# Second attention: the last group of heads in two pairs with a bank each, and the third group's output product between them

## The chip, the cores and the metric

One Trainium2 chip, 8 cores. Each core runs the same program on its own share of the rows and writes its own share of the output; no core waits for another inside the kernel. The metric is the device time in microseconds of the slowest core. Engines are called PE (TensorE), DVE (VectorE), ACT (ScalarE), POOL (GpSimd) and SP (SyncE) as in the profile.

## The reference, cut to what matters

Two layers, each an attention and a feed-forward part with residuals. The change touches only the second attention (16 query heads in 4 groups, head size 128, 256 context and 256 own keys, causal on the own keys):

```python
x = x + _L0_xattn_ref(_layernorm(x), ctx_2048, ...)
x = x + _L0_ffn_ref(_layernorm(x), ...)
x = x + _L1_xattn_ref(_layernorm(x), ctx_2048, L1_xattn_wq, ..., L1_xattn_wo, ...)   # changed part
x = x + _L1_ffn_ref(_layernorm(x), ...)

# inside _L1_xattn_ref, after norms and rotary embedding
scores = jnp.einsum('blhd,bmhd->bhlm', q, k_full) * scale + mask
probs = jax.nn.softmax(scores, axis=-1)
out = jnp.einsum('bhlm,bmhd->blhd', probs, v_full)
out = out.reshape(B, L, NUM_HEADS * HEAD_DIM)
return out @ wo
```

## The kernel before, in words

A core owns 128 query rows. Float32 operands are kept as a high and a low bf16 half, and a product of two such operands is three bf16 matmuls (`TERMS`). `second_attention` is one block in which each engine has its own hand-written instruction list; engines meet only through semaphores, so the order of the code of an engine is the order in which it runs. PSUM has 8 banks of 128 x 512 float32, called `bank[0]` to `bank[7]`.

The heads go in groups `u` = 0 to 3 (`KV1` = 4) of `REP1` = 4 heads, the keys in `NKT` = 4 tiles `k` of 128. For one group, the steps are:

- `scores(u, h)` on PE, `peak` and `shift` on DVE, `exps` on ACT: the unnormalised probabilities `E`.
- `spread(u, k)` on PE (L1240): four transposes of `E`, one key tile, into a bank. `high(u, k)` on ACT (L1022) copies the high half into `PTs` (printed as `ropeT` by the trace), `low(u, k)` on DVE (L1110) the low half, and signals `s_plo`.
- `product(u, k)` on PE (L1253): 4 heads x 3 terms = 12 matmuls that accumulate probabilities times values in `bank[6]`, one head in each quarter of the bank. The last one of a key tile signals `s_pv`.
- `weighed(u)` on DVE (L1138): `bank[6]` times the inverse sums into `ON`, signals `s_on`.
- `turn_back(u)` on PE (L1260): four transposes of `ON` back into `bank[6]`, signals `s_oT`.
- `turned_out(u)` on ACT (L1032) copies the high half of `bank[6]` into `OT` (printed as `room`), signals `s_ohi`; `attended(u)` on DVE (L1120) takes the low half and signals `s_olo`.
- `output(u)` on PE (L1273): 4 heads x 3 terms = 12 matmuls with the output weights, accumulating over all groups in `bank[7]`. The last of group 3 signals `s_y`, and DVE copies the sum to `XO` (L1163).

The groups are software-pipelined: in the loop over `u` PE has scores of the next groups and the output product of the group before to do while a group's chain runs. After the loop nothing of a later group is left. There PE runs, in this order: `spread(3, 0)`, `turn_back(2)`, `spread(3, 1..3)`, `output(2)`, the four `product(3, k)`, `turn_back(3)`, `output(3)`. `product(u, 0)` also waits for `s_olo` of the group before, since it overwrites `bank[6]`. `second_ffn` follows behind a barrier of all engines; it begins with a layer norm of `XO` on DVE and ACT and with warm-up matmuls (L85) on PE. ACT loads the table for Sqrt (L79) behind its last copy of the attention, ahead of the barrier. POOL splits late weights (`WB`, `WD`, `WDA`, `WDB`) into halves in the same stretch.

Of the kernel before, what the change touches and what calls it, by code (L numbers as in the profile page):

```python
# [8 lines left out]
ALU = mybir.AluOpType  # L9
# [809 lines left out]
def half(w, part):  # L819

    return w[..., 1 - part]
# [88 lines left out]
def second_attention(p):  # L910
# [3 lines left out]
    with ExitStack() as c:  # L914
# [23 lines left out]
        two = lambda r: r.rearrange("p (g n) -> p g n", g=2)  # L938
        over = lambda r, n: r.rearrange("p (o n) -> p o n", o=1).broadcast_to([P, n, r.shape[-1]])
        Qb = lambda u: bank[4 + u]  # L940
        Sb = lambda h: bank[(1, 2, 3, 0)[h]]

        turned = lambda u, k: bank[(4, 5, 4, 5)[k] if u < KV1 - 1 else (4, 5, 1, 2)[k]]
# [8 lines left out]
        with nc.Block() as block:  # L952
# [30 lines left out]
            def _(act):  # L983
# [46 lines left out]
                def turned_out(u):  # L1030
                    act.wait_ge(s_oT, u + 1)
                    act.activation(OT[:, 0, REP1 * u:REP1 * u + REP1, :], four(bank[6][:, :]), ACT.Copy).then_inc(s_ohi, 1)  # L1032

                for u in range(KV1):
                    high(u, 0)
                    if u >= 1:
                        turned_out(u - 1)
                    for k in range(1, NKT):
                        high(u, k)
                    if u + 1 < KV1:  # L1040
                        exps(u + 1, 2)
                        exps(u + 1, 3)
                    if u + 2 < KV1:
                        exps(u + 2, 0)
                        exps(u + 2, 1)
                turned_out(KV1 - 1)
                bring_table(p, act, ACT.Sqrt)

            @block.vector
            def _(v):  # L1050
# [85 lines left out]
                def weighed(u):  # L1136
                    v.wait_ge(s_pv, NKT * (u + 1))
                    v.tensor_tensor(ON[:, :, :], four(bank[6][:, :]), rs[:, u % 2, :].rearrange("p (h o) -> p h o", o=1).broadcast_to([P, REP1, HD1]),  # L1138
                                    ALU.mult).then_inc(s_on, 1)

                for u in range(KV1):
                    low(u, 0)
                    if u >= 1:
                        attended(u - 1)
                    low(u, 1)
                    if u + 1 < KV1:
                        peak(u + 1, 2)
                        peak(u + 1, 3)
                        shift(u + 1, 1)
                        inverse(u + 1, 0)  # L1150
                    low(u, 2)
                    low(u, 3)
                    if u + 2 < KV1:
                        peak(u + 2, 0)
                    if u + 1 < KV1:
                        inverse(u + 1, 1)
                    if u + 2 < KV1:
                        peak(u + 2, 1)
                        shift(u + 2, 0)
                    weighed(u)  # L1160
                attended(KV1 - 1)
                v.wait_ge(s_y, 1)
                v.tensor_copy(p.XO[:, :], bank[7][:, 0:D]).then_inc(s_dch, 1)  # L1163

# [1 line left out]
            def _(pe):  # L1166
# [90 lines left out]
                def turn_back(u):  # L1257
# [2 lines left out]
                        mm = pe.transpose(bank[6][:, h * P:(h + 1) * P], ON[:, h, :], p.identf[:, :])  # L1260
                    mm.then_inc(s_oT, 1)

                def output(u):
                    pe.wait_ge(s_olo, u + 1)
                    if u == 0:
                        pe.wait_ge(p.split_done, p.HAVE["WO"])
                        pe.wait_ge(s_xq, 2)
                        pe.wait_ge(p.loaded["sel"], 16)
                        for t in range(TB):
                            pe.matmul(bank[7][:, 0:D], p.sel[:, t, :], p.X[:, t, :], start=(t == 0), stop=False)  # L1270
                    for h in range(REP1 * u, REP1 * u + REP1):
                        for i, (x, w) in enumerate(TERMS):
                            mm = pe.matmul(bank[7][:, 0:D], OT[:, x, h, :], half(p.WO[:, h, :, :], w), start=False, stop=(h == H1 - 1 and i == 2))  # L1273
                    if u == KV1 - 1:
                        mm.then_inc(s_y, 1)

                for h in range(REP1):
                    scores(0, h)
# [29 lines left out]
                turn_back(KV1 - 2)  # L1308
                for k in range(1, NKT):
                    spread(KV1 - 1, k)  # L1310
                output(KV1 - 2)
                for k in range(NKT):
                    product(KV1 - 1, k)
                turn_back(KV1 - 1)
                output(KV1 - 1)


def second_ffn(p):
# [403 lines left out]
```

## Time and profile before

| | us |
|---|---|
| median of 3 runs | 211.4 (211.11 to 214.28) |
| profiled execution | 212.01 |
| its span, slowest core (core 7) | 210.2 |
| fastest core of it (core 6) | 206.8 |
| PE busy, of the span | 185.0 (88%) |
| DVE busy | 140.6 (67%) |
| ACT busy | 95.5 (45%) |
| POOL busy | 91.3 (43%) |

The span is from the first to the last instruction of a core; the profiled execution's time is 1.8 us longer, which lies around the span. In the rows below, a time of the timeline is microseconds from the start of the span. A matmul's busy time includes the time until its result has landed, so that matmuls in a row overlap: a run of n of them lasts n - 1 issue intervals and one duration. The granted clock is a share of full speed: 1.00 stands for 2.4 GHz and 0.50 for 1.2 GHz.

### The profile page before, as it was taken

Reading aid. Unit: us, or ns where it says so; the run is one execution under the profiler, and the core shown is the slowest. Engines: PE = TensorE matmul, PEld = TensorE weight load, DVE = VectorE, ACT = ScalarE, POOL = GpSimd, SP = SyncE. Lnnn points to the kernel's source line nnn. Section 1 sums busy time; section 2 is a strip of 40 time slices with the busy share of each in tenths; the row PEclk is TensorE's granted clock in tenths of the full one; section 3 lists DMA queues with packets and bytes.
Section 4 is the critical chain, followed back from the end, with each engine's and each line's share of the span. In section 5 each row is a group of like instructions: output and inputs, shape, how many; then the busy total and the mean of one; then the engine's idle time right before and its main releaser. Section 6 shows DMA issues by size and latency. Waiting matters only on the chain. (4 is left out here: it accounts for less than half of the span.)

```text
span 210.2 us, 3881 instructions; the slowest of 8 cores (206.8 to 210.2 us)
## 1 busy us (share of the span) xinstructions
PE 185.0 (88%) x1518; PEld 132.5 (63%) x1518; DVE 140.6 (67%) x314; ACT 95.5 (45%) x194; POOL 91.3 (43%) x105
## 2 busy tenths in 40 slices
PE   7379789999899788679899988999967999999994
PEld 2158457655455643349694556878754889888872
DVE  4458787875794879647997576847724761856663
ACT  2011479955535630513548557565515374322310
POOL 8996064979200300300069999999950000000000
PEclk9999999999999999579999999999999999999999
DMA  5899999990000000079995000000000000000000
GB/s 113 248 296 308 330 282 323 265 345 28 2 3 0 0 0 3 0 211 270 327 324 194 3 0 0 3 0 0 3 0 2 3 3 0 0 3 2 3 0 25
DMA packets 11608, 20.61 MB, mean 98 GB/s; under 512 B 1732, under 2 KB 7494, under 8 KB 11334
## 3 DMA queue, kind: packets, MB, share of 16 engines
q1 hardware_dynamic: 10374, 19.48, 30.3%
q10 hardware_dynamic: 928, 0.79, 1.4%
q0 software_dynamic: 288, 0.10, 0.5%
q8 instruction: 12, 0.20, 0.4%
q14 instruction: 6, 0.05, 0.1%
HBM read 20.33 MB, written 0.13 MB: 97 GB/s over the span
## 5 line engine op out<-in xcount | busy, mean ns | idle before, releaser
L826 POOL TENSOR_TENSOR kv_room<-kv_room 128x512 bf16<-128x512 f32 x6 | 6.6, 1118 | 47.5 <-DVE kv_room L1086 19.4
L1592 PE MATMUL d<-zm,WB 128*128 128x256 bf16 x168 | 19.3, 273 | 0.3 <-DVE zm L1466 0.3
L463 DVE TENSOR_REDUCE NM<-pair 128x2 bf16<-128x512 f32 (+1 forms) x24 | 15.8, 688 | 5.6 <-PE pair L578 3.5
L1592 PEld LDWEIGHTS d<-zm,WB 128*128 128x128 bf16 x168 | 16.3, 98 | 2.3 <-issue 0.5
L1014 ACT ACTIVATE E<-c,bias,rq 128x512 f32<-128x512 f32 x16 | 12.3, 774 | 4.9 <-DVE bias L1101 4.9
L1110 DVE TENSOR_TENSOR ropeT<-c,ropeT 128x512 bf16<-128x512 f32 x16 | 10.7, 685 | 5.6 <-ACT ropeT L1022 5.6
L826 POOL TENSOR_TENSOR WB<-WB 128x448 bf16<-128x448 f32 x16 | 14.3, 937 | 0.0
L1253 PE MATMUL c<-kv_room,ropeT 128*128 128x128 bf16 x192 | 13.0, 218 | 1.3 <-DVE ropeT L1110 1.2
L1022 ACT ACTIVATE ropeT<-c 128x512 bf16<-128x512 f32 x16 | 9.2, 599 | 9.4 <-PE c L1240 9.4
L1253 PEld LDWEIGHTS c<-kv_room,ropeT 128*128 128x128 bf16 x192 | 11.7, 96 | 2.8 <-DVE ropeT L1110 1.8
L1228 PE MATMUL c<-kv_room,QT 128*128 128x512 bf16 x48 | 13.0, 387 | 0.1
L79 ACT ACT_TABLE_LOAD x8 | 10.3, 1283 | 3.5 <-issue 3.4
L85 PE MATMUL pair<-warm 128*128 128x512 bf16 x31 | 9.4, 451 | 1.3 <-POOL warm L294 1.3
L1096 DVE TENSOR_REDUCE nm<-c 128x1 f32<-128x512 f32 x16 | 10.5, 680 | 0.1
L1607 PE MATMUL d<-WQ,WDA 128*128 128x256 bf16 x84 | 10.3, 272 | 0.0
L826 POOL TENSOR_TENSOR WQ<-WQ 128x4096 bf16<-128x4096 f32 x1 | 7.0, 7017 | 5.0 <-DMA WQ<-WQ_in 5.0
L1240 PE MATMUL c<-identf,E 128*128 128x128 f32 x64 | 9.1, 273 | 0.0
L388 ACT ACTIVATE kv_room<-pair 128x512 f32<-128x512 f32 x15 | 8.0, 619 | 2.5 <-PE pair L602 2.5
L1607 PEld LDWEIGHTS d<-WQ,WDA 128*128 128x128 bf16 x84 | 8.2, 97 | 1.1
L476 DVE CAST Qt<-pair 2x512 bf16<-2x512 f32 x8 | 5.6, 696 | 3.9 <-PE pair L592 3.8
L367 ACT ACTIVATE Qt<-pair,cols 99x512 bf16<-99x512 f32 x8 | 5.6, 708 | 5.1 <-PE pair L534 5.1
L826 POOL TENSOR_TENSOR WO<-WO 128x4096 bf16<-128x4096 f32 x1 | 7.0, 7016 | 1.9 <-DMA WO<-WO_in 1.9
(301 smaller groups left out, 471.6 us busy)
## 6 DMA issues: line engine op xcount, KB each, us to landing
WB<-WB_in SPq DMA_DIRECT2D x1, 3584.0 KB, 16.1
WQ<-WQ_in SPq DMA_DIRECT2D x1, 2048.0 KB, 17.4
WO<-WO_in SPq DMA_DIRECT2D x1, 2048.0 KB, 21.2
WG<-WG_in SPq DMA_DIRECT2D x1, 1792.0 KB, 14.0
WDA<-WDA_in SPq DMA_DIRECT2D x1, 1792.0 KB, 23.9
raw<-w12T_in SPq DMA_DIRECT2D x1, 1408.0 KB, 16.0
WA<-WA_in SPq DMA_DIRECT2D x1, 1024.0 KB, 23.3
WD<-WD_in SPq DMA_DIRECT2D x1, 896.0 KB, 19.7
```

What stands on the lines that cost most here:

```text
L79: act.activation(p.idle[:, :], p.eps[:, 0:1], function)
L85: pe.matmul(out, p.warm[:, 0:P], p.warm[:, :], start=True, stop=True)
L463: v.tensor_reduce(out, src, AX.X, ALU.max, negate=True).then_inc(s_fa, 1)
L826: return g.tensor_tensor(half(words, 1), words_f32(words), half(words, 0), ALU.subtract)
L1014: act.activation(E[:, u % 2, h, :], Sb(h)[:, :], ACT.Exp, bias=bias[:, u % 2, h:h + 1], scale=rq[:, 1, REP1 * u + h:REP1 * u + h + 1], acc ...
L1022: act.activation(PTs[:, i % 4, 0, :], turned(u, k)[:, :], ACT.Copy).then_inc(s_phi, 1)
L1096: ch.add(v.tensor_reduce(nm[:, u % 2, h:h + 1], Sb(h)[:, :], AX.X, ALU.max, negate=True))
L1110: v.tensor_tensor(PTs[:, i % 4, 1, :], turned(u, k)[:, :], PTs[:, i % 4, 0, :], ALU.subtract).then_inc(s_plo, 1)
L1228: pe.matmul(Sb(h)[:, :], half(QT[:, REP1 * u + h, :, :], x), half(p.KT[:, u, :, :], y), start=(i == 0), stop=False)
L1253: mm = pe.matmul(bank[6][:, h * P:(h + 1) * P], PTs[:, i % 4, x, h * P:(h + 1) * P], half(p.V[:, k, u * HD1:(u + 1) * HD1, :], y), start=( ...
L1592: mm = pe.matmul(lora(m, w), half(p.WB[:, w, t, m * P:(m + 1) * P, :], x), zm[:, y, w, t, :], start=(i == 0), stop=(i == 3 * ET1 - 1))
L1607: mm = pe.matmul(ranks(t), half(p.WDA[:, m, t * P:(t + 1) * P, :], x), HW[:, y, m, :], start=(m == 0 and i == 0), stop=(m == MT1 - 1 and i ...
```

## The change

Only the last group (u = 3) is treated differently, and only from its products on. Its four heads are cut into two pairs, r = 0 (heads 0 and 1 of the group) and r = 1 (heads 2 and 3). Pair 0 accumulates in `bank[6]`, pair 1 in `bank[3]`, which held scores earlier and is free by then. Each of `product`, `weighed`, `turn_back`, `turned_out` and `attended` gets a version for a pair. PE now does all products of pair 0, then all of pair 1, then transposes pair 0, does the first half of group 2's output product, transposes pair 1, does the second half, and then both pairs' own output products. `s_pv` is signalled once for a pair in place of once for a key tile.

```diff
--- before.py
+++ after.py
@@ -938,6 +938,8 @@
         two = lambda r: r.rearrange("p (g n) -> p g n", g=2)
         over = lambda r, n: r.rearrange("p (o n) -> p o n", o=1).broadcast_to([P, n, r.shape[-1]])
         Qb = lambda u: bank[4 + u]
+        Ob = lambda r: bank[(6, 3)[r]][:, 0:2 * P]
+        pair = lambda r: slice(H1 - REP1 + 2 * r, H1 - REP1 + 2 * r + 2)
         Sb = lambda h: bank[(1, 2, 3, 0)[h]]
 
         turned = lambda u, k: bank[(4, 5, 4, 5)[k] if u < KV1 - 1 else (4, 5, 1, 2)[k]]
@@ -1031,6 +1033,10 @@
                     act.wait_ge(s_oT, u + 1)
                     act.activation(OT[:, 0, REP1 * u:REP1 * u + REP1, :], four(bank[6][:, :]), ACT.Copy).then_inc(s_ohi, 1)
 
+                def pair_out(r):
+                    act.wait_ge(s_oT, KV1 + r)
+                    act.activation(OT[:, 0, pair(r), :], two(Ob(r)), ACT.Copy).then_inc(s_ohi, 1)
+
                 for u in range(KV1):
                     high(u, 0)
                     if u >= 1:
@@ -1043,7 +1049,8 @@
                     if u + 2 < KV1:
                         exps(u + 2, 0)
                         exps(u + 2, 1)
-                turned_out(KV1 - 1)
+                pair_out(0)
+                pair_out(1)
                 bring_table(p, act, ACT.Sqrt)
 
             @block.vector
@@ -1137,6 +1144,15 @@
                     v.wait_ge(s_pv, NKT * (u + 1))
                     v.tensor_tensor(ON[:, :, :], four(bank[6][:, :]), rs[:, u % 2, :].rearrange("p (h o) -> p h o", o=1).broadcast_to([P, REP1, HD1]),
                                     ALU.mult).then_inc(s_on, 1)
+
+                def weighed_pair(r):
+                    v.wait_ge(s_pv, NKT * (KV1 - 1) + r + 1)
+                    v.tensor_tensor(ON[:, 2 * r:2 * r + 2, :], two(Ob(r)), rs[:, (KV1 - 1) % 2, 2 * r:2 * r + 2].rearrange("p (h o) -> p h o", o=1).broadcast_to([P, 2, HD1]),
+                                    ALU.mult).then_inc(s_on, 1)
+
+                def attended_pair(r):
+                    v.wait_ge(s_ohi, KV1 + r)
+                    v.tensor_tensor(OT[:, 1, pair(r), :], two(Ob(r)), OT[:, 0, pair(r), :], ALU.subtract).then_inc(s_olo, 1)
 
                 for u in range(KV1):
                     low(u, 0)
@@ -1157,8 +1173,12 @@
                     if u + 2 < KV1:
                         peak(u + 2, 1)
                         shift(u + 2, 0)
-                    weighed(u)
-                attended(KV1 - 1)
+                    if u + 1 < KV1:
+                        weighed(u)
+                weighed_pair(0)
+                weighed_pair(1)
+                attended_pair(0)
+                attended_pair(1)
                 v.wait_ge(s_y, 1)
                 v.tensor_copy(p.XO[:, :], bank[7][:, 0:D]).then_inc(s_dch, 1)
 
@@ -1260,6 +1280,32 @@
                         mm = pe.transpose(bank[6][:, h * P:(h + 1) * P], ON[:, h, :], p.identf[:, :])
                     mm.then_inc(s_oT, 1)
 
+                def product_pair(r):
+                    for k in range(NKT):
+                        if r == 0:
+                            if k == 0:
+                                pe.wait_ge(s_olo, KV1 - 1)
+                            pe.wait_ge(s_plo, NKT * (KV1 - 1) + k + 1)
+                        for h in range(2):
+                            for n, (x, y) in enumerate(TERMS):
+                                at = (2 * r + h) * P
+                                mm = pe.matmul(Ob(r)[:, h * P:(h + 1) * P], PTs[:, k, x, at:at + P], half(p.V[:, k, (KV1 - 1) * HD1:KV1 * HD1, :], y),
+                                               start=(k == 0 and h == 0 and n == 0), stop=(k == NKT - 1 and h == 1 and n == 2))
+                    mm.then_inc(s_pv, 1)
+
+                def turn_back_pair(r):
+                    pe.wait_ge(s_on, KV1 + r)
+                    for h in range(2):
+                        mm = pe.transpose(Ob(r)[:, h * P:(h + 1) * P], ON[:, 2 * r + h, :], p.identf[:, :])
+                    mm.then_inc(s_oT, 1)
+
+                def output_heads(heads, last):
+                    for h in heads:
+                        for i, (x, w) in enumerate(TERMS):
+                            mm = pe.matmul(bank[7][:, 0:D], OT[:, x, h, :], half(p.WO[:, h, :, :], w), start=False, stop=(last and h == heads[-1] and i == 2))
+                    if last:
+                        mm.then_inc(s_y, 1)
+
                 def output(u):
                     pe.wait_ge(s_olo, u + 1)
                     if u == 0:
@@ -1268,11 +1314,7 @@
                         pe.wait_ge(p.loaded["sel"], 16)
                         for t in range(TB):
                             pe.matmul(bank[7][:, 0:D], p.sel[:, t, :], p.X[:, t, :], start=(t == 0), stop=False)
-                    for h in range(REP1 * u, REP1 * u + REP1):
-                        for i, (x, w) in enumerate(TERMS):
-                            mm = pe.matmul(bank[7][:, 0:D], OT[:, x, h, :], half(p.WO[:, h, :, :], w), start=False, stop=(h == H1 - 1 and i == 2))
-                    if u == KV1 - 1:
-                        mm.then_inc(s_y, 1)
+                    output_heads(range(REP1 * u, REP1 * u + REP1), False)
 
                 for h in range(REP1):
                     scores(0, h)
@@ -1308,11 +1350,16 @@
                 turn_back(KV1 - 2)
                 for k in range(1, NKT):
                     spread(KV1 - 1, k)
-                output(KV1 - 2)
-                for k in range(NKT):
-                    product(KV1 - 1, k)
-                turn_back(KV1 - 1)
-                output(KV1 - 1)
+                product_pair(0)
+                product_pair(1)
+                before = REP1 * (KV1 - 2)
+                turn_back_pair(0)
+                output_heads(range(before, before + 2), False)
+                turn_back_pair(1)
+                output_heads(range(before + 2, before + REP1), False)
+                for r in range(2):
+                    pe.wait_ge(s_olo, KV1 + r)
+                    output_heads(range(H1 - REP1 + 2 * r, H1 - REP1 + 2 * r + 2), r == 1)
 
 
 def second_ffn(p):
```

PE, from the transposes of group 3 to the end of the block. `identf,E` are transposes of probabilities, `kv_room,ropeT` the products with the values, `identf,ON` the transposes back, `WO,room` the output product; `plo6`, `olo6` and `on6` are the semaphores `s_plo`, `s_olo`, `s_on`. Before:

```order
L1240 MATMUL c<-identf,E 128x128 x11
L1273 MATMUL c<-WO,room 128x256 [waits olo6]
L1273 MATMUL c<-WO,room 128x256 x11
L1253 MATMUL c<-kv_room,ropeT 128x128 [waits plo6,olo6]
L1253 MATMUL c<-kv_room,ropeT 128x128 x11
L1253 MATMUL c<-kv_room,ropeT 128x128 [waits plo6]
...
L1260 MATMUL c<-identf,ON 128x128 [waits on6]
L1260 MATMUL c<-identf,ON 128x128 x3
L1273 MATMUL c<-WO,room 128x256 [waits olo6]
L1273 MATMUL c<-WO,room 128x256 x11
L952 UNCONDITIONAL_BRANCH
```

The same place now:

```order
L1260 MATMUL c<-identf,E 128x128 x11
L1292 MATMUL c<-kv_room,ropeT 128x128 [waits plo6,olo6]
L1292 MATMUL c<-kv_room,ropeT 128x128 x5
...
L1292 MATMUL c<-kv_room,ropeT 128x128 x29
L1299 MATMUL c<-identf,ON 128x128 [waits on6]
L1299 MATMUL c<-identf,ON 128x128
L1305 MATMUL c<-WO,room 128x256 x6
L1299 MATMUL c<-identf,ON 128x128 [waits on6]
L1299 MATMUL c<-identf,ON 128x128
L1305 MATMUL c<-WO,room 128x256 x6
L1305 MATMUL c<-WO,room 128x256 [waits olo6]
L1305 MATMUL c<-WO,room 128x256 x5
L1305 MATMUL c<-WO,room 128x256 [waits olo6]
L1305 MATMUL c<-WO,room 128x256 x5
```

The twelve output matmuls of group 2 moved from ahead of the products to between and behind the two pairs of transposes; of the 48 products 18 stand behind a wait for an earlier key tile and 30 (6 of pair 0, 24 of pair 1) behind the last one.

DVE, at the end of the block; `ropeT` are the low halves of the probabilities, `ON` and `room` the two steps named above. Before:

```order
L1110 TENSOR_TENSOR ropeT<-c,ropeT 128x512 [waits phi6] x3
L1138 TENSOR_TENSOR ON<-c,rs 128x512 [waits pv6]
L1120 TENSOR_TENSOR room<-c,room 128x512 [waits ohi6]
L1163 COPY XO<-c 128x256 [waits y6]
L952 UNCONDITIONAL_BRANCH
```

and now:

```order
L1117 TENSOR_TENSOR ropeT<-c,ropeT 128x512 [waits phi6] x3
L1150 TENSOR_TENSOR ON<-c,rs 128x256 [waits pv6] x2
L1155 TENSOR_TENSOR room<-c,room 128x256 [waits ohi6] x2
L1183 COPY XO<-c 128x256 [waits y6]
L954 UNCONDITIONAL_BRANCH
```

One instruction of 512 columns became two of 256, twice; ACT's last copy into `room` was cut in the same way.

## Rows read from the trace of the kernel before

**Rows 1.** Cores view: span and mean granted TensorE clock of a core.
```profile
core 6: 206.8 us, clock 1.000
core 7: 210.2 us, clock 0.984
```
**Rows 2.** Windows view: busy us (xcount) by engine, granted clock, DMA share, GB/s.
```profile
175.00:206.00 31.00, 30.78 (x282) 26.18 (x280) 19.54 (x54) 9.10 (x26) 0.00 (x0) 1.00 0.01 1
```
**Rows 3.** Timeline of PE, core 7: start, us, group, [idle before <- releaser].
```profile
149.33 1.47 PE L1240 MATMUL c<-identf,E 128*128 128x128 f32 x12
150.91 1.53 PE L1273 MATMUL c<-WO,room 128*128 128x256 bf16 x12
152.28 2.88 PE L1253 MATMUL c<-kv_room,ropeT 128*128 128x128 bf16 x48
155.95 0.65 PE L1260 MATMUL c<-identf,ON 128*128 128x128 f32 x4 [0.79 <-DVE ON L1138]
158.02 1.53 PE L1273 MATMUL c<-WO,room 128*128 128x256 bf16 x12 [1.42 <-DVE room L1120]
```
**Rows 4.** Timeline of DVE, core 7, the same stretch.
```profile
150.16 0.69 DVE L1120 TENSOR_TENSOR room<-c,room 128x512 bf16<-128x512 f32 x1 [0.31 <-ACT room L1032]
150.76 1.88 DVE L1110 TENSOR_TENSOR ropeT<-c,ropeT 128x512 bf16<-128x512 f32 x3
155.20 0.69 DVE L1138 TENSOR_TENSOR ON<-c,rs 128x512 f32<-128x512 f32 x1 [2.56 <-PE c L1253]
157.27 0.69 DVE L1120 TENSOR_TENSOR room<-c,room 128x512 bf16<-128x512 f32 x1 [1.38 <-ACT room L1032]
159.59 0.42 DVE L1163 COPY XO<-c 128x256 f32<-128x256 f32 x1 [1.63 <-PE c L1273]
160.33 0.43 DVE L1428 BATCH_NORM_STATS2 stD<-XO 128x6 f32<-128x256 f32 x1 [0.32 <-PEq L952]
```
**Rows 5.** Timeline of ACT, core 7, the same stretch.
```profile
156.64 0.60 ACT L1032 ACTIVATE room<-c 128x512 bf16<-128x512 f32 x1 [5.05 <-PE c L1260]
157.25 1.28 ACT L79 ACT_TABLE_LOAD   x1
```
**Rows 6.** Timelines of DVE and PE, core 7, an earlier product that waited.
```profile
144.40 0.69 DVE L1110 TENSOR_TENSOR ropeT<-c,ropeT 128x512 bf16<-128x512 f32 x1 [0.22 <-ACT ropeT L1022]
...
145.15 0.86 PE L1253 MATMUL c<-kv_room,ropeT 128*128 128x128 bf16 x12 [0.29 <-DVE ropeT L1110]
```
**Rows 7.** Groups by line, shapes apart: busy, mean ns of one.
```profile
L1253 PE MATMUL c<-kv_room,ropeT 128*128 128x128 bf16 x192 | 13.0, 218 | 1.3 <-DVE ropeT L1110 1.2
L1240 PE MATMUL c<-identf,E 128*128 128x128 f32 x64 | 9.1, 273 | 0.0
L1273 PE MATMUL c<-WO,room 128*128 128x256 bf16 x48 | 6.1, 275 | 1.5 <-DVE room L1120 1.4
L1381 ACT ACTIVATE BS<-d 128x256 f32<-128x256 f32 x7 | 2.4, 382 | 1.1 <-PE d L1550 1.1
L1506 DVE TENSOR_TENSOR yt<-d,MK 128x256 f32<-128x256 f32 x4 | 1.5, 418 | 1.3 <-PE d L1607 1.3
```
**Rows 8.** Timeline of POOL, core 7, its last group.
```profile
153.02 2.04 POOL L826 TENSOR_TENSOR WDB<-WDB 128x512 bf16<-128x512 f32 x2
```
**Rows 9.** Windows of PE, core 7: length, busy (xcount), granted clock, DMA share, GB/s.
```profile
84.50:94.00 9.50, 6.69 (x26) 0.64 0.33 92
```
**Rows 10.** Timelines of PE, one stretch on core 7.
```profile
82.93 1.18 PE L806 MATMUL pair<-identb,h 128*128 128x128 bf16 x12 [1.00 <-DVE h L767]
...
93.70 2.78 PE L1178 MATMUL c<-hT,WK 128*128 128x256 bf16 x24 [1.50 <-DVE hT L1060]
```
**Rows 11.** The same stretch on core 0.
```profile
84.63 1.19 PE L806 MATMUL pair<-identb,h 128*128 128x128 bf16 x12 [0.99 <-DVE h L767]
...
93.02 2.78 PE L1178 MATMUL c<-hT,WK 128*128 128x256 bf16 x24 [1.50 <-DVE hT L1060]
```
**Rows 12.** Page: granted TensorE clock in 40 slices of 5.26 us, in tenths.
```profile
PEclk9999999999999999579999999999999999999999
```

## The prediction

> **What bounds the kernel now.** I read the cores view first: the slowest core is core 7 with a span of 210.2 us, and core 6 is 3.4 us faster [rows 1]. The reader should see that one core's span is the metric, and that all cores go through the changed stretch alike. Then the windows: from 175 us to 206 us PE is busy for 30.78 of 31 us at a granted clock of 1.00 [rows 2], so the tail of the program is bound by PE. Whatever makes the second attention end earlier therefore moves all of the rest forward, if nothing else holds it at the barrier.
>
> The end of the second attention is another matter. The timeline of PE [rows 3] shows twelve transposes until 150.80, the output product of group 2 from 150.91, then the 48 products of group 3 from 152.28 to 155.16, and then a chain with nothing beside it: DVE scales from 155.20 to 155.89 [rows 4], PE transposes from 155.95 to 156.60 [rows 3], ACT copies from 156.64 to 157.24 [rows 5], DVE subtracts from 157.27 to 157.96 [rows 4], and PE starts the last output product at 158.02 and ends it at 159.55 [rows 3]. DVE copies the sum from 159.59 to 160.01, and the next part starts at 160.33 [rows 4]. PE waits twice in this chain, 155.16 to 155.95 and 156.60 to 158.02, which is 2.21 us. The change goes after these two waits.
>
> **What PE's work costs.** The issue intervals come from the same rows. 48 products last 2.88 us and one of them 0.218 us [rows 3, 7], so the interval is (2.88 - 0.218) / 47 = 0.057 us. Twelve output matmuls last 1.53 us, one 0.275 us: (1.53 - 0.275) / 11 = 0.114 us. Four transposes last 0.65 us, one 0.273 us: 0.126 us. The number of matmuls is the same before and after (48, 4 and 24), so PE's work of this stretch does not change: 48 x 0.057 + 4 x 0.126 + 24 x 0.114 = 5.98 us. Only the idle time does.
>
> **Removed cover.** Before, the output product of group 2 stood ahead of the products and covered the time in which DVE makes the low halves of the last three key tiles. These run from 150.76 to 152.64 [rows 4], at (1.88 - 0.69) / 2 = 0.60 us apart, so they land at about 151.45, 152.05 and 152.64. Now PE has only 18 products (3 x 6 of pair 0) to do before the last of them, 18 x 0.057 = 1.03 us of work. An earlier product that waited for such a half began 0.06 us after it (DVE 144.40 + 0.69 = 145.09, PE 145.15) [rows 6]. So the last six products of pair 0 start at 152.70, where the old order would be 0.42 us into its products. From 150.91 to 152.70 PE idles 1.79 - 1.03 = 0.76 us. That is the price of the change. What PE waits for there, the three low halves, is itself unchanged: DVE does the same instructions up to there, and ACT too. No instruction that these two run ahead of them moved.
>
> **The new order, step by step, on core 7's clock.** From 152.70 on:
>
> - six products of pair 0 and 24 of pair 1: 30 x 0.057 = 1.71, to 154.41. The last of pair 0 lands at 152.70 + 5 x 0.057 + 0.218 = 153.20, the last of pair 1 at 154.57.
> - DVE scales pair 0 under pair 1's products. No row of before has this step at 256 columns. The nearest is a product of a 128x256 PSUM tile with an SBUF tile, 0.42 us [rows 7]; the upper end is the 512-column instruction itself, 0.69 [rows 4]. With 0.42 it is done at 153.66, with 0.69 at 153.93, long before PE asks at 154.41.
> - two transposes of pair 0, 0.25, to 154.66, landed at 154.81.
> - six output matmuls of group 2, 6 x 0.114 = 0.68, to 155.34. DVE scales pair 1 under them: 154.57 + 0.04 + 0.42 = 155.03, and PE needs it at 155.34. With 0.69 it would be 155.30 and 0.06 more, 0.02 late.
> - two transposes of pair 1, 0.25, to 155.59, landed at 155.74. Six output matmuls, 0.68, to 156.27.
> - meanwhile ACT copies pair 0: a 256-column copy out of PSUM is 0.38 [rows 7], the upper end is 0.60 [rows 5]. With 0.38: 154.85 to 155.23, DVE subtracts to 155.68. Pair 1: ACT 155.78 to 156.16, DVE 156.19 to 156.61. At the upper ends the second is ready at 155.78 + 0.60 + 0.03 + 0.69 = 157.10.
> - own output of pair 0 from 156.27 (ready since 155.68), to 156.95; own output of pair 1 from 156.95 (ready at 156.61 + 0.06), and the last result at 156.95 + 5 x 0.114 + 0.275 = 157.80.
>
> Before, that was 159.55. The gain is 1.75 us. The same from the idle time: the two waits of 2.21 us go, with two landings at the end of a run that now overlap (0.16 and 0.15), which makes 2.52, and 0.76 comes in, 1.76.
>
> At the upper ends of the halves' price pair 1 waits until 157.16 instead of 156.95, and the first wait costs 0.02, so the gain is 1.52. A gain over 1.75 would need an earlier low half, and nothing moves that. So the sum is 1.52 to 1.75, and I take 1.74 (the two ways of adding it up, less their rounding), since the 256-column rows are the same kinds of instruction out of the same memory, and the upper ends are only bounds.
>
> **What each cut costs.** Two instructions of 0.42 us in place of one of 0.69 us are 0.15 us more, on DVE twice, and on ACT 2 x 0.38 - 0.60 = 0.16 us [rows 4, 5, 7]. I cost all three at nothing, because pair 1's half runs under six output matmuls (0.68 us) each time, and 0.29 us are left where it is tightest. If no cover were there, the three would cost 0.46 us.
>
> The Trainium skill speaks against such cuts: "VectorE: DVE Perf Modes", section "The TRN2 errata — SBUF-src ops pay a fixed extra latency per instruction", tells one to cut no smaller than 512 elements because a fixed cost comes with each instruction, and gives 120 + FD cycles at 0.96 GHz for a VectorE instruction out of PSUM. By it a half costs 0.39 us as an estimate, and a cut 0.125 us more than the whole, close to the 0.15 us of the rows.
>
> **Behind the output.** ACT's table load follows its last copy. It took 1.28 us [rows 5]. Now it can run from 156.17 to 157.45, and DVE's copy of the sum ends at 157.80 + 0.04 + 0.42 = 158.26, so the load stays hidden by 0.8 us. POOL's last split ends at 155.06 [rows 8], 3.2 us ahead of that barrier. The DMA share of the later window is 0.01 [rows 2], so no late load waits to take the gain. The barrier itself was 0.32 us from the copy to the next start [rows 4] and stays. `second_ffn` is unchanged and starts 1.74 us earlier. The changed kernel's span should be 210.2 - 1.74 = 208.46, and a profiled execution 212.01 - 1.74 = 210.3. The profiled execution stood 0.6 us above the median of the runs, so against the median the result is 211.4 - 1.7 = 209.7 us, 0.8% faster.
>
> **Rivals.**
>
> - *The cuts are not hidden.* If the halves' fixed costs all lie on the path, the gain is 1.74 - 0.46 = 1.28, and the time 210.1. For it: PE's order has each pair of transposes directly ahead of six output matmuls, so each half has one such piece for cover and no more. Against: 0.29 us of slack at the tightest place. This is the rule of the page named above applied in full. Chance 5%.
> - *The barrier holds the gain.* Some engine is not ready earlier, and the time stays at 211.4. The candidates are ACT's table load, with 0.8 us to spare, and POOL, with 3.2 us. Either would need to be off by more than its whole slack. Chance 4%.
> - *TensorE's clock falls, and the kernel is slower.* On core 7 the clock was 0.64 on average from 84.5 to 94 [rows 9], with a part at 1.2 GHz, after a stretch of warm-up matmuls, a pause of 1.00 us and bf16 transposes. From the start of `L806` to that of `L1178` it took 93.70 - 82.93 = 10.77 us [rows 10], where core 0 took 93.02 - 84.63 = 8.39 [rows 11]: the fall costs 2.38 us. The new order opens a similar place: transposes from 149.33 on, then small pieces with 0.76 us of idle until 152.70. If the clock falls there on the slowest core, the sum is 211.4 - 1.74 + 2.38 = 212.0. It decides the sign as soon as the fall costs more than 1.74 us. Against: the old order had 2.21 us of waits from 155 to 158, the slices there (30 and 31) show no fall [rows 12], and these waits go. Chance 7%.
>
> A sentence of the skill bears on the last one: "TensorE: Matmul & The Clock Gate", Part 1, says that the gate slows an array that was idle and that activity releases it. By that page the removal of the two waits makes a fall near 158 us less likely.
>
> **How the numbers follow.** My forecast, a gain of 1.52 to 1.75, has 80%, the three rivals have 16%, and 4% stay for what I have not thought of. The forecast's own range is 209.6 to 209.9 by the sum. The runs before lay at 211.1, 211.4 and 212.0 (the profiled one), 0.9 us apart without any cause in the change. So the range is 209.7 - 0.9 = 208.8 at the low end, and 210.1 + 0.9 = 211.0 at the high end, with the first rival in it. The clock's fall (212.0) and the gain held at the barrier (211.4) stay outside with 11 in 100. The measurement can tell about 2% from no change, which is 4.2 us. No case of the above reaches that; 1% for faster and 2% for slower are for the unknown.
>
> **What the profile after would show.** PE idles for about 0.76 us in pieces ahead of the last products of pair 0, and then hardly at all until 157.8 (on core 7's old clock). The pairs' DVE instructions take 0.42 us, ACT's 0.38 us. From the end of the twelve transposes `identf,E` to the end of the output product it should be 157.80 - 150.80 = 7.0 us, where it was 8.75 us. From the last output matmul to the start of the next part it should be 0.78 us as before. The forecast is wrong in its sum if PE waits for `s_on` or `s_olo` of pair 1, wrong in its price of cover if the last product of pair 0 starts later than 1.9 us behind the transposes, and wrong behind the attention if ACT's table load ends after the copy to `XO`, or if a clock below 1.00 shows after 147 us.

## The result, and the profile after

The changed kernel took 210.61 us (median of 20 runs, 208.69 at the lowest), the kernel before 213.32 us (median of 20 runs on the same chips, 211.11 at the lowest). The ratio is 0.9889, with a 95% interval of 0.9862 to 0.9916: 1.1% faster. The forecast was 209.7 us and 0.8%. In some executions of either kernel the cores of one die run at a lower granted clock than those of the other; the ratios leave these, and executions far above the fastest, out (which is why they are not the quotient of the medians), and the profiled execution of the changed kernel is one, with the lower clock ahead of the changed stretch and 1.00 on all eight cores within it.

The page of the slowest core, core 1 (span 210.5 us): what each engine did in all has hardly moved, except that DVE and ACT have two and one instructions more.

```profile
PE 185.3 (88%) x1518; PEld 132.6 (63%) x1518; DVE 141.5 (67%) x316; ACT 95.7 (45%) x195; POOL 91.2 (43%) x105
```

The timeline of PE on core 1 (start, us, group, idle before and its releaser), which answers to [rows 3]:

```profile
151.42 1.47 PE L1260 MATMUL c<-identf,E 128*128 128x128 f32 x12
153.00 3.67 PE L1292 MATMUL c<-kv_room,ropeT 128*128 128x128 bf16 x48
156.50 0.39 PE L1299 MATMUL c<-identf,ON 128*128 128x128 f32 x2
156.72 0.84 PE L1305 MATMUL c<-WO,room 128*128 128x256 bf16 x6
157.41 0.38 PE L1299 MATMUL c<-identf,ON 128*128 128x128 f32 x2
157.62 2.20 PE L1305 MATMUL c<-WO,room 128*128 128x256 bf16 x18
160.61 0.35 PE L1567 MATMUL d<-wealth,ones 1*128 1x8 f32 x2 [0.79 <-PEq L954]
```

The two waits of 0.79 and 1.42 us are gone; no row but the last, which starts the next part, shows idle time. The price stands inside the row of the 48 products: it lasts 3.67 us where the same 48 took 2.88 [rows 3], so PE waited 0.79 us among them. From the start of the twelve transposes to the first instruction of the next part it is 160.61 - 151.42 = 9.19 us, where it was 160.33 - 149.33 = 11.00 [rows 3, 4]. This distance is the measure in all that follows, called the stretch. It is a good one, because it is nearly free of scatter: 11.00 to 11.02 us on the eight cores of the kernel before, 9.19 to 9.20 on those of the changed one.

DVE on the same core, for [rows 4]:

```profile
152.85 1.88 DVE L1117 TENSOR_TENSOR ropeT<-c,ropeT 128x512 bf16<-128x512 f32 x3
155.34 0.42 DVE L1150 TENSOR_TENSOR ON<-c,rs 128x256 f32<-128x256 f32 x1 [0.61 <-PE c L1292]
156.70 0.42 DVE L1150 TENSOR_TENSOR ON<-c,rs 128x256 f32<-128x256 f32 x1 [0.94 <-PE c L1292]
157.34 0.43 DVE L1155 TENSOR_TENSOR room<-c,room 128x256 bf16<-128x256 f32 x1 [0.22 <-ACT room L1038]
158.24 0.42 DVE L1155 TENSOR_TENSOR room<-c,room 128x256 bf16<-128x256 f32 x1 [0.47 <-ACT room L1038]
159.86 0.42 DVE L1183 COPY XO<-c 128x256 f32<-128x256 f32 x1 [1.20 <-PE c L1305]
```

and ACT, for [rows 5]:

```profile
156.92 0.38 ACT L1038 ACTIVATE room<-c 128x256 bf16<-128x256 f32 x1 [3.24 <-PE c L1299]
157.82 0.38 ACT L1038 ACTIVATE room<-c 128x256 bf16<-128x256 f32 x1 [0.52 <-PE c L1299]
158.22 1.28 ACT L79 ACT_TABLE_LOAD   x1
159.52 0.20 ACT L79 ACTIVATE idle<-eps 128x1 f32<-128x1 f32 x1
```

Pair 1's scaling ends at 157.12, and with the 0.06 us of [rows 6] PE could go on at 157.18; it asks at 157.41, so 0.23 us are to spare. Pair 1's subtraction ends at 158.66, PE asks for it with its last six matmuls, at 157.62 + 12 x 0.114 = 158.99, so 0.27 us are to spare.

Behind the stretch, from the next part's first instruction to the end, the two profiles read alike: 49.83 to 50.12 us on the cores before, 49.80 to 49.90 after. So the 1.81 us of the stretch pass whole to the end of each core. What scatters is the time ahead of the stretch, where the two kernels are the same: the twelve transposes begin between 145.96 and 149.33 us on the cores of the one profile (148.1 on average), and between 146.30 and 151.42 (148.1 again) on the other's.

### The profile page after: what moved, and what is told of

Read it like the earlier page. It is cut to its first block and busy times, and to the rows that moved or that the text cites. A ratio compares the mean times of both kernels' runs of the same rounds, so it can differ in the third digit from the quotient of the medians.

```text
span 210.5 us, 3884 instructions; the slowest of 8 cores (205.4 to 210.5 us)
## 1 busy us (share of the span) xinstructions
PE 185.3 (88%) x1518; PEld 132.6 (63%) x1518; DVE 141.5 (67%) x316; ACT 95.7 (45%) x195; POOL 91.2 (43%) x105
## 5 line engine op out<-in xcount | busy, mean ns | idle before, releaser
L1273 PE MATMUL c<-kv_room,ropeT 128*128 128x128 bf16 x144 | 10.1, 218 | 1.3 <-DVE ropeT L1117 1.2
L1273 PEld LDWEIGHTS c<-kv_room,ropeT 128*128 128x128 bf16 x144 | 8.9, 96 | 2.8 <-DVE ropeT L1117 1.8
L580 PE MATMUL pair<-Km,Qt 99*128 99x512 bf16 x16 | 6.1, 380 | 1.7 <-DVE NM L463 1.7
```

What stands on the lines that cost most here:

```text
L1273: mm = pe.matmul(bank[6][:, h * P:(h + 1) * P], PTs[:, i % 4, x, h * P:(h + 1) * P], half(p.V[:, k, u * HD1:(u + 1) * HD1, :], y), start=( ...
```

## Experiments

The theory: the stretch is a schedule of fixed durations. The pairs, with the moved output product between them, take 2.52 us of waiting off PE, the place that the output product left costs 0.76 us ahead of the last low half, and what comes out is 1.76 us by the prediction's sum. The rivals: that the moved output product is the cover that matters and the pairs do little; that the cuts cost on the path; that the barrier, or something outside of the stretch, has a share. The stretch is read from one profiled execution of each version, on all of its eight cores. Of the versions without a ratio there is only this profiled execution to go by.

### The change again, and the whole run against the stretch

No edit.

> The changed kernel again, as the yardstick for the others on the same chip. The measure is the stretch from the start of the last twelve transposes of probabilities to the first instruction of the next part: 11.00 us in the kernel before (149.33 to 160.33 on core 7), 9.20 us in the profile of the changed kernel (core 6, 146.96 to 156.16). Theory: the stretch is the whole effect, so 9.20 us again, and the ratio to before is 0.991 to 0.993. Rival (something outside the stretch is faster too, since the ratio measured first, 0.9889, stands for 2.3 us): a ratio near 0.989 and another stretch of the trace that is shorter at the same granted clock.

The stretch was 9.19 to 9.20 us on all eight cores, and the ratio 0.9946, with an interval of 0.9911 to 0.9981 (median 211.15 us). So it was smaller than the first ratio, and next to the 1.81 us that the stretch stands for (1.81 / 213.3, a ratio of 0.9915) the one lies below and the other above. A second time, beside the last version below:

> The changed kernel once more, on one chip with the weave, to set the gain of the whole run against that of the stretch. Theory (the gain of the whole run is the 1.81 us of the stretch, and the two ratios measured, 0.9889 and 0.9946, differ by scatter that arises ahead of the stretch): a ratio near 0.9915 with an interval that holds it, and 9.20 us in the profile. Rival (part of the gain is elsewhere, or part of it gets lost): an interval that leaves 0.9915 out.

The ratio was 0.9936, interval 0.9894 to 0.9978 (median 210.93 us), the stretch 9.19 to 9.20 us. All three intervals hold 0.9915, the first (0.9862 to 0.9916) only at its upper edge and the second (0.9911 to 0.9981) only near its lower. Nothing in the profiles is faster outside of the stretch, and nothing of the gain is lost behind it: from the next part's first instruction to the end it was 49.80 to 50.09 us on the 16 cores of these two profiles. The rival of a second source finds no support. The ratios go by the slowest core of each execution, which scatters most. The median over the spans of all cores in all executions is steadier: 207.25 us against 208.95 in the first of these two comparisons and 206.95 against 208.75 in the second, 1.7 and 1.8 us less, as the stretch says.

### Pairs without the move

```diff
+                output(KV1 - 2)
                 product_pair(0)
                 product_pair(1)
-                before = REP1 * (KV1 - 2)
                 turn_back_pair(0)
-                output_heads(range(before, before + 2), False)
                 turn_back_pair(1)
-                output_heads(range(before + 2, before + REP1), False)
```

> The pairs with a bank each, but group 2's output product back in its old place ahead of the products. Theory of the sum (pairs hide each other's chain; the moved output product gives with one hand what it takes with the other): no idle before the products, then 0.4 us of waiting of PE between the two pairs of transposes, and 0.4 us more ahead of the first own output; a stretch of 9.2 to 9.3 us, a gain of 1.7 us of the 1.8. Rival (the moved output product is the cover that matters, as the change is built): the waits of 2.21 us mostly come back, and the stretch is above 10 us.

The stretch was 9.36 us on seven cores and 9.37 on one, so the gain is 1.64 us where the full change has 1.81. It is 0.06 us over the 9.3 of the expectation, and far from the rival's 10. The ratio was 0.9947 (0.9905 to 0.9989). By whole runs this cannot be told from the change's 0.9946 and 0.9936; by the stretch it can. The timeline of PE, core 3, shows the trade:

```profile
151.29 1.54 PE L1305 MATMUL c<-WO,room 128*128 128x256 bf16 x12
152.66 2.89 PE L1292 MATMUL c<-kv_room,ropeT 128*128 128x128 bf16 x48
155.39 0.38 PE L1299 MATMUL c<-identf,ON 128*128 128x128 f32 x2
156.06 0.44 PE L1299 MATMUL c<-identf,ON 128*128 128x128 f32 x2 [0.30 <-DVE ON L1150]
156.71 1.59 PE L1305 MATMUL c<-WO,room 128*128 128x256 bf16 x12 [0.20 <-DVE room L1155]
```

The 48 products take 2.89 us again, with no wait among them, and PE waits for pair 1's scaling and for pair 0's subtraction instead. The idle time in brackets counts only from the landing of the matmul before. Counted from when PE could have gone on, the waits are longer: from the first transposes (155.39) to the own output product (156.71) it is 1.32 us, of which the four transposes hold PE for 0.44, and the last row is 0.06 us longer than 1.53, which makes 0.94 us. Moving the output product turns them into one wait of 0.79 us ahead of the last low half. That the title names the move beside the pairs should not mislead: on top of the pairs it is worth 0.17 us. Whether each pair needs a bank of its own is not shown: no run has both pairs in one bank.

### The move without pairs

The kernel before, with only PE's order changed:

```diff
-                output(KV1 - 2)
                 for k in range(NKT):
                     product(KV1 - 1, k)
+                before = REP1 * (KV1 - 2)
+                output_heads(range(before, before + 2))
                 turn_back(KV1 - 1)
+                output_heads(range(before + 2, before + REP1))
                 output(KV1 - 1)
```

> The kernel before with only the order on PE changed: the four products of the last group first, then half of group 2's output product, the transposes back, the other half, the own output. No pairs, one bank. Theory: each half covers 0.68 us of the two waits of 0.79 and 1.42 us, and since twelve products stand behind each low half PE never idles ahead of them (12 x 0.057 = 0.68 us against 0.60 us between the halves): the stretch is 9.6 to 9.7 us, a gain of about 1.35 us. Rival (the cuts into pairs do nearly all): above 10.3 us.

The stretch was 9.64 to 9.65 us, a gain of 1.36, and the ratio 0.9952 (0.9919 to 0.9986). PE's timeline:

```profile
151.77 2.90 PE L1253 MATMUL c<-kv_room,ropeT 128*128 128x128 bf16 x48
154.50 0.84 PE L1266 MATMUL c<-WO,room 128*128 128x256 bf16 x6
155.45 0.66 PE L1260 MATMUL c<-identf,ON 128*128 128x128 f32 x4
155.94 0.84 PE L1266 MATMUL c<-WO,room 128*128 128x256 bf16 x6
157.52 1.54 PE L1266 MATMUL c<-WO,room 128*128 128x256 bf16 x12 [0.73 <-DVE room L1120]
```

With all four heads in each key tile the products need no cover at all: they take 2.90 us, where those behind the old output product took 2.88 [rows 3]. A change of order alone, with no new instruction, reaches three quarters of the gain. The two halves of the change overlap: 1.64 and 1.36 us alone, 1.81 together.

### Products tile by tile: the weave

The change's price is the 0.79 us, which arises because pair 0's products alone are too little work ahead of the last low half. Here both pairs take each key tile in turn, and the output product is spread anew:

```diff
-                product_pair(0)
-                product_pair(1)
+                for k in range(NKT):
+                    product_tile(0, k)
+                    product_tile(1, k)
                 before = REP1 * (KV1 - 2)
+                output_heads(range(before, before + 1), False)
                 turn_back_pair(0)
-                output_heads(range(before, before + 2), False)
+                output_heads(range(before + 1, before + 2), False)
                 turn_back_pair(1)
```

`product_tile(r, k)` is the body of the loop of `product_pair(r)`.

> The pairs and their banks as changed, but the products run key tile by key tile, six of pair 0 and six of pair 1 for each, and group 2's output product is divided one head, transposes of pair 0, one head, transposes of pair 1, two heads. Theory: the idle time of 0.76 us ahead of the last low half goes, because 36 products stand ahead of it in place of 18, and the halves still hide; PE works without a gap: a stretch of 8.5 us, 0.7 us less than the change. Rival (PE is not short of work there but slowed by the waits for each low half themselves, or switching banks every six matmuls costs time): 9.0 us or more.

The stretch was 8.47 to 8.51 us: 2.53 us off the kernel before and 0.73 off the change. The ratio to the kernel before was 0.9872 (0.9811 to 0.9934, median 210.02 us). PE works without a gap from the first product on:

```profile
151.86 2.90 PE L1291 MATMUL c<-kv_room,ropeT 128*128 128x128 bf16 x48
154.59 0.50 PE L1305 MATMUL c<-WO,room 128*128 128x256 bf16 x3
154.94 0.44 PE L1299 MATMUL c<-identf,ON 128*128 128x128 f32 x2
155.21 0.51 PE L1305 MATMUL c<-WO,room 128*128 128x256 bf16 x3
155.55 0.38 PE L1299 MATMUL c<-identf,ON 128*128 128x128 f32 x2
155.77 2.20 PE L1305 MATMUL c<-WO,room 128*128 128x256 bf16 x18
158.75 0.35 PE L1569 MATMUL d<-wealth,ones 1*128 1x8 f32 x2 [0.78 <-PEq L954]
```

The waits for each low half and the switch of banks every six matmuls cost at most 0.02 us together, 2.90 us for the 48 products in place of 2.88 (2.94 on one core, the one with a stretch of 8.51). Run again beside the change on one chip:

> The weave again beside it. Theory: 8.47 us in the stretch, 2.53 us less than before, a ratio near 0.988, and a median about 0.7 us below the changed kernel's. Rival (the first ratio of the weave, of few runs, was luck): a ratio of 0.992 or more.

8.47 to 8.48 us, a ratio of 0.9902 (0.9856 to 0.9948), and a median of 210.16 us beside 210.93 for the change. The difference of 0.77 us fits the 0.73 of the stretch, though the two intervals of whole runs overlap (0.9894 to 0.9978 for the change). The ratio came out above the 0.988 expected, which its interval holds; it does not reach the rival's 0.992, which the interval holds too. The ratio does not decide between them. The stretch does, and the median over the spans of all cores points the same way: 206.00 us for the weave, 206.95 for the change beside it and 208.75 for the kernel before.

### Tile by tile alone, and half of the output product ahead

The weave changes two things. Its first alone, with the output product divided as in the change:

```diff
                 before = REP1 * (KV1 - 2)
-                output_heads(range(before, before + 1), False)
                 turn_back_pair(0)
-                output_heads(range(before + 1, before + 2), False)
+                output_heads(range(before, before + 2), False)
                 turn_back_pair(1)
```

> The change with the products run key tile by key tile for both pairs, as in the weave, but group 2's output product divided as in the change. Theory: the idle time ahead of the last low half goes, but pair 0 is finished only 0.34 us before pair 1, so PE waits 0.34 us ahead of the first transposes back: the stretch is 8.8 us. Rival (the tile-by-tile products alone make the weave's 0.73 us): 8.5 us.

8.81 to 8.86 us. The wait moved to where the theory puts it, ahead of the first transposes back, for pair 0's scaling (core 5; its products start at 152.01):

```profile
155.08 0.44 PE L1299 MATMUL c<-identf,ON 128*128 128x128 f32 x2 [0.18 <-DVE ON L1150]
```

The bracket counts from the landing of the last product. PE could have gone on 0.06 us behind that product's start, at 154.75, and counted from there the wait is 0.33 us, where 0.34 was expected. So of the weave's 0.73 us the tiles give 0.38 and the one head ahead of the transposes 0.35. The other way to fill the idle time is the change with half of the output product back in its old place:

```diff
+                before = REP1 * (KV1 - 2)
+                pe.wait_ge(s_olo, KV1 - 1)
+                output_heads(range(before, before + 2), False)
                 product_pair(0)
                 product_pair(1)
-                before = REP1 * (KV1 - 2)
                 turn_back_pair(0)
-                output_heads(range(before, before + 2), False)
+                output_heads(range(before + 2, before + 3), False)
                 turn_back_pair(1)
-                output_heads(range(before + 2, before + REP1), False)
+                output_heads(range(before + 3, before + REP1), False)
```

> The change with the first half of group 2's output product back ahead of the products and the other half one head behind each pair of transposes. Theory (the 0.76 us of idle can be filled by any work, and the rest still covers the halves but for 0.15 us): the stretch is 8.6 to 8.7 us. Rival (the output product is needed whole behind the transposes as cover): 9.1 us or more.

8.77 to 8.78 us, 0.08 more than the upper end that I had written, and well below the rival's 9.1. The products' row lasts 2.98 us, so 0.10 us of waiting for the low half is left. This is what the expectation had missed: six output matmuls and 18 products are 0.68 + 1.03 = 1.71 us of work for the 1.79 us until the last low half. What it had allowed, 0.15 us for the single head behind each pair of transposes, came out near:

```profile
150.26 0.86 PE L1305 MATMUL c<-WO,room 128*128 128x256 bf16 x6
150.96 2.98 PE L1292 MATMUL c<-kv_room,ropeT 128*128 128x128 bf16 x48
153.77 0.38 PE L1299 MATMUL c<-identf,ON 128*128 128x128 f32 x2
153.99 0.50 PE L1305 MATMUL c<-WO,room 128*128 128x256 bf16 x3
154.45 0.44 PE L1299 MATMUL c<-identf,ON 128*128 128x128 f32 x2
```

From 153.99 the three matmuls take 3 x 0.114 = 0.34 us, and the transposes start 0.12 us behind that, at 154.45, when pair 1's scaling has ended.

### What the cuts cost

DVE's two instructions on pair 1 are each run twice, the first time into a spare tile that nothing reads:

```diff
                     v.wait_ge(s_pv, NKT * (KV1 - 1) + r + 1)
+                    if r == 1:
+                        v.tensor_tensor(spare[:, 0, :, :], two(Ob(r)), rs[...], ALU.mult)
                     v.tensor_tensor(ON[:, 2 * r:2 * r + 2, :], ...)
...
                     v.wait_ge(s_ohi, KV1 + r)
+                    if r == 1:
+                        v.tensor_tensor(spare[:, 1, :, :], two(Ob(r)), OT[:, 0, pair(r), :], ALU.subtract)
                     v.tensor_tensor(OT[:, 1, pair(r), :], ...)
```

> The changed kernel with DVE's two instructions on pair 1 each run twice (the first time into a spare tile), so that each half costs about 0.37 us more. In the profile of the change pair 1's scaling is ready 0.23 us before PE asks for it, and its subtraction 0.27 us before. Theory (the price of the cuts is hidden, with just that slack): only what exceeds the slack shows, 0.14 + 0.10 us, so the stretch of 9.20 us becomes 9.4 to 9.5. Rival (the halves are on the path): 0.74 us more, 9.9 us or above.

9.43 to 9.47 us. Two instructions added cost 0.24 us in all, about what exceeds the slack of 0.23 and 0.27 us read from the profile of the change. DVE's rows, core 7, show the first of them, run twice:

```profile
154.59 0.42 DVE L1152 TENSOR_TENSOR spare<-c,rs 128x256 bf16<-128x256 f32 x1 [0.93 <-PE c L1297]
154.93 0.41 DVE L1153 TENSOR_TENSOR ON<-c,rs 128x256 f32<-128x256 f32 x1
```

and PE's rows what it waited for:

```profile
155.40 0.44 PE L1304 MATMUL c<-identf,ON 128*128 128x128 f32 x2
155.67 2.28 PE L1310 MATMUL c<-WO,room 128*128 128x256 bf16 x18
```

The second start is only 0.34 us behind the first, not the 0.37 that I had expected. Past the slack that is 0.34 - 0.23 = 0.11 us at the scaling and 0.34 - 0.27 = 0.07 at the subtraction. The other 0.06 us fits the transposes: those that PE had to wait for hold it for 0.27 us (155.40 to 155.67), where those of the change held it for 0.21. So the cuts, which cost 0.15 us and less than that slack, were hidden.

### What the barrier can bear

One more table load of ScalarE ahead of that of Sqrt:

```diff
                 pair_out(1)
+                act.activation(more[:, :], p.eps[:, 0:1], ACT.Silu)
                 bring_table(p, act, ACT.Sqrt)
```

> The changed kernel with one more table load of ScalarE (Silu, with its one-column activation, about 1.48 us) between its last copy and the load of Sqrt. Theory: ScalarE is ready 0.56 us before the copy to XO ends, so the barrier opens 0.92 us later and the stretch is 10.1 us. Rival (the load is not what the barrier can wait for): 9.20 us as before; or, if the barrier was already held by ScalarE, 10.7 us.

10.10 to 10.11 us: the barrier waits for ScalarE now, and opens 0.90 us later than in the change. With 1.48 us added it means that 0.58 us were to spare, near the 0.56 us read from the rows (the activation behind the load ends at 159.72, the copy to `XO` at 160.28). In the change, the barrier does not hold the gain.

This run showed something else, behind the stretch. From the next part's first instruction to the end took 49.8 to 49.9 us on cores 2, 6 and 7, as in all other profiles, but 51.35 on core 0 and 52.56 to 52.61 on cores 1, 3, 4 and 5. The windows view of PE, 159 to 165 us (length, busy and count, granted clock, DMA share, GB/s), of core 1:

```profile
159.00:165.00 6.00, 6.00 (x38) 0.51 0.01 3
```

and of core 2:

```profile
159.00:165.00 6.00, 5.90 (x81) 1.00 0.01 3
```

In this stretch core 1 ran at 1.2 GHz, and its 48 matmuls behind the layer norm took 4.45 us where core 2's took 2.84:

```profile
162.54 4.45 PE L1588 MATMUL d<-hTd,WA 128*128 128x128 bf16 x48
160.72 2.84 PE L1588 MATMUL d<-hTd,WA 128*128 128x128 bf16 x48
```

Ahead of it PE had waited for the barrier longer than in any other version, on all eight cores (core 1):

```profile
157.71 0.35 PE L1569 MATMUL d<-wealth,ones 1*128 1x8 f32 x2 [1.69 <-PEq L955]
```

Core 1's granted clock was 1.00 through this wait and for 1.3 us of work behind it, to 159 us; then it was 0.50 until about 166.

## Why the prediction was right

It forecast a faster kernel by 1.7 us, and the stretch shows 1.8 on every core.

- **Same work, less idle.** Right. PE has the same number of matmuls, and each of the two waits named in [rows 3] is gone.
- **Removed cover.** Forecast 0.76 us of idle ahead of the last low half, measured 0.79 (3.67 - 2.88).
- **The new order.** Forecast 7.00 us from the end of the transposes `identf,E` to the end of the output product. Measured 159.82 - 152.89 = 6.93. The difference is in the transposes back: two of them hold PE for 0.22 us (156.50 to 156.72), where I had 0.25 from a run of four.
- **Price of the halves.** Forecast 0.42 us on DVE and 0.38 on ACT, and the rows say 0.42, 0.43 and 0.38; they are hidden, with 0.23 us to spare at the tightest place, the scaling, and 0.27 at the subtraction. The prediction called 0.29 us at the subtraction the tightest; by its own steps the scaling had less, 155.34 - 155.09 = 0.25. The run with doubled instructions shows that they are hidden. By the Trainium skill, "VectorE: DVE Perf Modes", section "The TRN2 errata — SBUF-src ops pay a fixed extra latency per instruction", each instruction brings a fixed cost. This trace agrees: half of the columns take 0.42 us where all take 0.69. As long as PE has other work, the cost of a cut does not show in the time, and the pairs gain far more than it.
- **Barrier and table load.** Right that it does not hold the gain. The slack was 0.56 us and not 0.8, mostly because I had left out the one-column activation of 0.20 us behind the load.
- **Clock.** No fall: 1.00 from 147 to 204 us on all eight cores of the changed kernel. The place that I had named for a fall, the 0.8 us of idle ahead of the low halves, brought none in 24 core executions of the change. The run with the late table load showed one at another place, behind the barrier, when PE's wait there had grown from 0.79 to 1.69 us.
- **The level of the time.** This is the term that was off. I took 211.4 us, the median of three runs, for the kernel before; over 20 runs it was 213.32. The forecast's 209.7 came from there, and the changed kernel's median of 210.61 stands 0.9 us above it, inside the range only because this was wide for run scatter. That it lies inside is in part luck: the level was 1.9 us too low, and the first comparison showed 2.7 us between the medians, more than the stretch gives. With 213.32 - 1.81 = 211.5 the median would have been outside the 208.8 to 211.0, as the second median of the changed kernel, 211.15, is. The size of the gain was near (0.8%, beside 1.1% and, in the two later comparisons, 0.5% and 0.6%).

What the prediction did not see is how the gain divides. It credited the two waits to the change as a whole. The pairs alone reach 1.64 us and the order alone 1.36, and the change pays 0.79 us for an idle time that the weave avoids.

What stays open: why the slowest cores gave 2.4 us (0.9889) in the first comparison and 1.1 and 1.4 in the two others. The stretch and what lies behind it give 1.8 in every profile, and the spans of all cores 1.7 and 1.8. The likely rest is scatter ahead of the stretch, which was not traced to its source.

## What to carry to other kernels

At the end of a software pipeline, where the next item's work no longer covers a chain across engines, split the last item (here each part had a bank of its own; one shared bank was not tried), and put the remaining independent matmuls in small pieces into the waits, each as long as the chain it covers. Here the split alone gave 1.64 us, the order alone 1.36. Lay the durations from the profile end to end before choosing an order: the same instructions gave 9.20, 8.82, 8.78 and 8.47 us, and the arithmetic ahead of the runs told these within about 0.1 us. Accumulate the parts side by side, input by input, rather than one after the other, when their inputs arrive one by one. And for a gain below 1%, compare the distance between two fixed instructions on all cores; here it repeated within 0.05 us for each version, where the gain by whole runs was 2.4, 1.1 and 1.4 us for one pair of kernels.

## What the hardware showed that I had not expected

Behind a longer wait of PE at the barrier its clock fell on some cores. With 0.78 or 0.79 us of waiting there, all 88 core executions of the eleven other profiles took 49.8 to 50.1 us for the rest. With 1.69 us, the granted clock fell to 1.2 GHz on five cores of eight and stayed at 1.00 on the other three; the fall cost 1.5 us on one and 2.7 to 2.8 us on four. So the wait that was longer by 0.90 us went with up to 3.7 us of lost time. This is one profile, five cores against none of 88, and it was not repeated; that the wait is the cause, and not the table load that made it, is the likely reading and not shown. By the Trainium skill, "TensorE: Matmul & The Clock Gate", Part 1, an idle array is slowed and activity releases it, at moments that do not depend on where a kernel starts. That the same wait of 1.69 us was followed by a fall on five cores and by none on three agrees with this.
